# Experts: four weight loads no longer held back until the first gathered rows have landed

## The diff under test

The wait before the third load (`j == EARLY`, with `EARLY = 2`) is removed in both expert sublayers. The loads themselves, their order, their slots and all other waits stay.

```diff
--- before.py
+++ after.py
@@ -106,7 +106,7 @@
 RC_N = RC_MTOK + PICKS
 EW_A, EW_B, EW_2, EW_BA, EW_BB, EW_B2, EW = 0, 512, 1024, 1536, 1540, 1544, 1672
 PICK_ACT = tuple(n for n in range(PICKS) if n % 16 in (5, 6, 7, 14, 15))
-WSLOT, XSLOT, YSLOT, EARLY = 6, 6, 3, 2
+WSLOT, XSLOT, YSLOT = 6, 6, 3
 
 LC_WQ, LC_WKV, LC_WP, LC_BP, LC_CW, LC_CB, LC_MASK, LC_HEADS, LC_N = 0, 128, 384, 512, 640, 643, 644, 772, 788
 
@@ -425,8 +425,6 @@
                 sp.wait_ge(*at("table", i, 1))
                 for j in range(NTILE):
                     slot = (before * NTILE + j) % WSLOT
-                    if j == EARLY:
-                        sp.wait_ge(sem(f"xt_in{before * NTILE % XSLOT}"), landed(before * NTILE, XSLOT))
                     if j >= WSLOT:
                         sp.wait_ge(*at("y", i, j - WSLOT + 1))
                     expert = sp.value_load(tab[0:1, j:j + 1], min_val=0, max_val=E_ - 1)
```

## What the kernel has to compute

```python
xn = x * jax.lax.rsqrt(jnp.mean(x * x, axis=-1, keepdims=True) + eps) * ln_w
logits = xn @ Wg + bg
vals, idx = jax.lax.top_k(logits, K)
topk_w = jax.nn.softmax(vals, axis=-1)
...
def step(acc, params):
    W1a_e, b1a_e, W1b_e, b1b_e, W2_e, b2_e, w_e = params
    a = xf @ W1a_e + b1a_e
    b = xf @ W1b_e + b1b_e
    y = jax.nn.silu(a) * b @ W2_e + b2_e
    return (acc + w_e[:, None] * y, None)
```

## Where the time went without the edit

| what | value |
|---|---|
| time before, median of 3 runs (lowest to highest) | 845.16 us (844.49 to 847.91) |
| profiled execution, its own time | 845.23 us |
| its span in the trace | 843.4 us |
| granted TensorE clock, mean of the span | 0.895 |
| PE busy | 660.8 us (78%) |
| DVE busy / ACT busy | 487.8 us (58%) / 441.0 us (52%) |
| POOL busy | 331.8 us (39%) |
| weight loads of the experts | 48 of 836.0 KB, median 4.7 us from issue to landing |
| gathers of rows | 80, median 3.4 us from issue to landing |

### Its profile

The page is one execution under the profiler, slowest core; times in us unless marked ns, Lnnn a source line. Parts: engine busy times, 40 slices in busy tenths (PEclk is TensorE's granted clock), DMA queues, the critical chain, the costliest instruction groups (busy, mean ns, idle before and its releaser), DMA issues.

```text
span 843.4 us, 13483 instructions
## 1 busy us (share of the span) xinstructions
PE 660.8 (78%) x4694; PEld 493.6 (59%) x4694; DVE 487.8 (58%) x1449; ACT 441.0 (52%) x867; POOL 331.8 (39%) x393
## 2 busy tenths in 40 slices
PE   4479799539999998338799759999928866999990
PEld 2257687312222224126689749999916765999990
DVE  7887757961111113987873735555755783555573
ACT  6364332569999996826431454444516165444450
POOL 2291221312223221447130265775542026577553
PEclk8589999969999999759999859999967986999995
DMA  8100000258400000000000257666630026766654
GB/s 336 70 0 1 1 1 2 96 172 284 152 2 1 2 1 1 4 0 1 1 2 1 57 166 260 200 200 195 203 110 1 1 52 210 233 207 214 201 161 155
DMA packets 35687, 83.36 MB, mean 99 GB/s; under 512 B 5024, under 2 KB 19872, under 8 KB 35104
## 3 DMA queue, kind: packets, MB, share of 16 engines
q1 hardware_dynamic: 30496, 71.87, 25.9%
q0 software_dynamic: 5120, 10.58, 4.4%
HBM read 65.62 MB, written 16.81 MB: 98 GB/s over the span
## 4 chain that ended last, share of the span: by engine, by line
PE 57%; DVE 21%; ACT 10%; issue 6%; DMA 4%; POOL 1%; SPq 0%; DVEq 0%; ACTq 0%
PE ps L1918 17%; PE ps L1929 8%; PE ps L1830 5%; ACT arena L1410 4%; PE ps L1599 4%; PE ps L1725 3%; PE ps L1813 3%; DVE arena L705 2%; PE ps L1697 2%; DVE arena L703 2%; PE ps L1706 2%; ACT Xn L1236 1%; DVE stats L610 1%; DVE arena L782 1%; DMA arena<-xs,wq 1%
## 5 line engine op out<-in xcount | busy, mean ns | idle before, releaser
L1918 PE MATMUL ps<-arena 128*128 128x256 f32 (+1 forms) x768 | 154.0, 352 | 2.4 <-issue 1.2
L1466 ACT ACTIVATE arena<-ps,arena 128x256 f32<-128x256 f32 (+1 forms) x192 | 84.3, 439 | 126.1 <-issue 76.4
L1410 ACT ACTIVATE arena<-ps 128x512 f32<-128x512 f32 (+3 forms) x192 | 138.2, 826 | 3.4 <-PE ps L1813 2.1
L1918 PEld LDWEIGHTS ps<-arena 128*128 128x128 f32 x768 | 128.5, 196 | 17.6 <-issue 3.5
L955 DVE SCALAR_TENSOR_TENSOR arena<-ps,arena 128x256 f32<-128x256 f32 (+1 forms) x192 | 84.4, 440 | 81.1 <-ACT arena L1466 79.1
L583 POOL DMA_INDIRECT yd<-arena,wq x80 | 78.6, 983 | 67.2 <-DVE arena L977 56.3
L547 POOL DMA_INDIRECT arena<-xs,wq x80 | 77.6, 970 | 31.4 <-issue 15.2
L535 POOL TENSOR_SCALAR_AFFINE_SELECT arena<-arena 128x512 f32<-128x512 f32 x64 | 40.6, 634 | 113.7 <-ACT arena L1410 113.7
L1830 PE MATMUL ps<-arena 128*32 128x512 f32 (+3 forms) x768 | 82.7, 502 | 2.4 <-DVE arena L1188 1.6
L1929 PE MATMUL ps<-arena 128*128 128x128 f32 x640 | 79.5, 276 | 2.1 <-DVE arena L977 2.1
L1929 PEld LDWEIGHTS ps<-arena 128*128 128x128 f32 x640 | 75.3, 192 | 2.5 <-issue 2.4
(11 more groups left out here) (295 smaller groups left out, 1287.2 us busy)
## 6 DMA issues: line engine op xcount, KB each, us to landing
arena<-in_wall SPq DMA_DIRECT2D x48, 836.0 KB, 4.7
arena<-scr_q SPq DMA_DIRECT2D x8, 512.0 KB, 6.9
arena<-scr_k SPq DMA_DIRECT2D x8, 512.0 KB, 8.5
arena<-yd SPq DMA_DIRECT2D x8, 512.0 KB, 5.4
xs<-Xn SPq DMA_DIRECT2D x8, 260.0 KB, 5.1
scr_q<-arena SPq DMA_DIRECT2D x4, 384.0 KB, 4.2
scr_k<-arena SPq DMA_DIRECT2D x4, 384.0 KB, 4.0
arena<-xs,wq POOLq DMA_INDIRECT x80, 3.4
```

The source lines that it names most:

```text
L1410: nc.scalar.activation(Pa[:, s_ % 3, 2 * u:2 * u + 2, 0:n], ps[:, 2 * w:2 * w + 2, 0:n], ACT.Exp, scale=AD ** -0.5).then_inc(sem("exp", i), 1)
L1466: nc.scalar.activation(sl[:, k % 3, 0:rows], ps[:, k % 3, 0:rows], ACT.Silu, bias=raw[:, slot, EW_BA + f:EW_BA + f + 1]).then_inc(sem("sil ...
L1918: ins = mm(ps[:, bank, 0:rows], raw[:, slot, w + P * f:w + P * (f + 1)], xTt[:, j % 2, 0:rows], start=True, stop=True)
```

## Measured

Run time stayed within half a per cent, up by 0.47%.

The changed kernel took 850.88 us (median of 42 runs), the kernel before 847.74 us in the 42 runs beside them. The ratio is 1.0047, with a 95% interval of 1.0033 to 1.006: 0.5% slower, 4.0 us by the ratio. One run of the changed kernel took 2,210 us, for a reason that stays open; the ratio leaves it out, and the median without it is 850.80 us. The quotient of the two medians is a little smaller, 1.0037 (3.1 us). The profiled execution took 852.26 us, with a span of 850.5 us and a mean granted clock of 0.891; that of before had 843.4 us and 0.895.

A forecast was written before the change was run, and what follows sets the result against it. TensorE was taken to wait at each expert stage's head only for the first gathered rows, so no gain; 0.8 + 1.2 us of later gathers + 0.5 us of clock = 2.5 us over 845.16, giving 847.7 us, range 844.7 to 855.

The forecast's parts named there:

- The frame: Head of each expert stage: TensorE waits only for the first gathered rows, so four earlier loads gain about nothing.
- The term for the gather: First gather of each expert stage lands later beside the loads: 0.8 us in the first, about 1.2 us in the second.
- The term for the clock: TensorE may run its first tile at the lower clock somewhat longer: about 0.5 us.
- The strongest way to a slower end: Gather queues behind all six loads, to 505.3 us; first rows over 5 us late in each stage, 857 us in all.

## Review

### Why the prediction was nearly right, and what it missed

**The frame held.** It was foretold that no load is waited for at the head of an expert stage, so that sending four of them out early can gain nothing, and that the harm, if any, comes through the first gather of rows. The profile after has no new wait but TensorE's for those rows: 4.55 us in place of 2.52 in the first stage, 4.45 in place of 1.96 in the second. 847.7 us were forecast in a range of 844.7 to 855; 850.88 us were measured, and the ratio of 1.0047 (1.0033 to 1.006) puts the change at 4.0 us where 2.5 us had been expected. This lies just inside the most likely of the three outcomes (within 0.5%, chance 0.62). A second measurement, with a ratio of 1.0094, lies in the next one (over 0.5% slower, 0.35), so that the first fell inside is in part luck.

**The main cause is that the first gathered rows land later**, because a third weight load now stands in the DMA queues ahead of them and three more share the engines with them. Two sets of runs show the two halves of this. Late rows are enough: with the loads as before and only the gathers issued 3.5 us later, TensorE took its first rows 3.0 us later over both stages, and the kernel took 850.93 us against 845.81 (ratio 1.0051, 1.003 to 1.0072). And the loads ahead make the rows late: in windows of half a microsecond the gather's first packet moved 1.5 to 2.0 us after its issue with hardly a packet of a load left ahead and with one load, 2.0 to 2.5 us with two (first stage), and 4.2 to 4.7 us with three and with all six, in these two after 358 and 360 packets of loads, at 144 for each load. The ratios follow: 0.9955 with one load ahead, 1 with two, 1.0027 with three.

**The term for the gather was too small.** It was put at 0.8 and 1.2 us of lateness, 2.0 in all, from a gather issued in the kernel before at about 504 us, amid its next four loads, which landed in 6.2 us. That was a good model: three loads had gone out in the 2.8 us before it, as before the first gather of the changed kernel. In the first profile of the changed kernel the first gather took 7.4 us in both stages, and TensorE began 2.0 and 2.5 us later, 4.5 in all. In a second profile it took 6.2 and 6.7 us, 2.6 in all, and with more dummy work on TensorE 6.3 and 6.6 us, 2.9 in all beside a kernel before treated alike. So the term was short by 0.6 to 2.5 us: the second stage came later than forecast each time, and what the loads behind the gather take from it, 0 to 1.2 us, differs between executions.

**The term for the clock was too small for the profiled execution.** 0.5 us had been expected. The first tile ran at 1.2 GHz (granted clock 0.50, 3.75 us for 16 multiplications that take 2.38 us at 2.4 GHz) in both stages. In the first stage it had done so before the change too (3.76 us), and in the second partly (3.04 us), so the first tile added 0.7 us. The larger part, 2.2 us, is the second tile of the first stage, which also ran mostly at 1.2 GHz (5.89 us in place of 3.69). From the first rows to the third tile, both stages together, this made 20.9 us in place of 17.9. How much of it is due to the change on the average stays open: the kernel before with its gathers 0.8 us later, where TensorE waited for the rows as long as in the kernel before (11.7 against 12.0 us), also had 20.5 us there, at a ratio of 1.0011 (0.9989 to 1.0032). With TensorE kept busy until about the rows' arrival the changed kernel took 846.54 us (ratio 0.9997) and the kernel before, treated alike, 843.98 (0.9967). 0.0030 stays between them, 2.5 us, beside 2.9 us of later rows. The rest of the change's 0.0047 or 0.0094, that is 1.4 or 5.4 us, goes with the filling; each of these ratios is uncertain by about 0.002. The Trainium skill, page "TensorE: Matmul & The Clock Gate", section "HAM oscillation — how this bites in real kernels", tells of a kernel whose waits for DMA bring the clock down before each piece of work. By that rule, the trace agrees in the second stage: the clock was 0.88 over the wait and 0.50 over the first tile behind it, and 1.00 over the first tile once the wait was filled. In the first stage the clock stood at 0.50 before the wait already, so there the wait had nothing to bring down.

**The strongest way to a slower end did not come.** It had the gather stand behind all six loads, to land near 505 us, and the time at 857 us. It landed at 501.8 us: it stands behind most of three (360 packets, 2.5 loads), and shares the engines with the other three. From 498.7 to 501.4 us, 60 packets of gathers and 138 of loads moved side by side. The Trainium skill, page "DMA: Bandwidth & Descriptors", section "Queues, rings and completion order", says that each DMA engine takes turns between its queues, a packet at a time, and that such a packet holds some 9 to 17 descriptors typically. From 498.7 us on the trace agrees that the queues share. Whether it agrees before that it can't show. The gather was issued at 494.40 us, and not one of its packets moved until 498.6; its first packet came 4.4 us after the issue, and 1.8 to 2.0 us of this it also takes with next to nothing ahead. In the rest, about 2.5 us, one more load went by, which is 9 of the trace's packets for each of 16 engines (144 in all), and so may be a single packet as the page counts them. What the measurement does show is that a gather's turn can come a whole load late.

**What stays open.** A second measurement of the changed kernel, of 6 runs, gave 851.99 us against 845.51 (ratio 1.0094, 1.0071 to 1.0117), above the first and outside its interval. The direction and the main cause are shown; the size is 4 to 8 us by the ratios, and why the two measurements differ is not known.

### What to carry to other kernels

A transfer that the first work of a stage waits for should be issued with as few bulk loads ahead of it as that work allows, even when the loads go through another queue; count the loads issued before it first. Here the second cost some 2 us of landing time in each stage and the third 0.8 to 1.4 us, and the last three together 0 to 1.2 us. When a load has nobody waiting for it, sending it earlier is not free. And a wait on TensorE at the head of a stage should be priced with the clock behind it: dummy work up to about the arrival of the data took 0.33% off the kernel before (no run here went on beyond the arrival).

### What was not expected of the hardware

A gather of 128 rows (66.6 KB) from another queue stood still for 4.2 us with three loads ahead of it, then moved among the rest; with hardly a packet ahead, or one load, it stood still for 1.5 to 2.0 us. Issued 0.8 us later behind two loads, it lost nothing: TensorE took its rows 4.1 us after the issue in place of 5.4. In the second expert stage of the changed kernel the clock rose to 2.4 GHz while TensorE stood idle and was back at 1.2 GHz when the rows came (0.88 over the wait, 0.50 over the first tile). The kernel before got faster by 0.33% (843.98 us against 846.36) from ten more dummy multiplications, five in each expert stage, since its first tiles then ran at 2.4 GHz. And the kernel with one load ahead of the gather was the fastest of all, 0.45% below the kernel before, although its second tile waited 1.58 and 1.92 us for weights.
